# Partition order of the image rows: from (row, channel) to (half of a block, channel, row), with loads of two adjacent rows

**Profiler page.** The page is one execution under the profiler, slowest core; times in us unless marked ns, Lnnn a source line. Parts: engine busy times, 40 slices in busy tenths (PEclk is TensorE's granted clock), DMA queues, the critical chain, the costliest instruction groups (busy, mean ns, idle before and its releaser), DMA issues.

```text
span 496.2 us, 7957 instructions; the slowest of 8 cores (468.8 to 496.2 us)
## 1 busy us (share of the span) xinstructions
PE 367.2 (74%) x2819; PEld 231.7 (47%) x2819; DVE 313.0 (63%) x518; ACT 308.3 (62%) x300; POOL 39.0 (8%) x50
## 2 busy tenths in 40 slices
PE   0565756658075530779997699999986888999994
PEld 0122322323032220347774466789954555566773
DVE  1687988577188888796575077575465455475740
ACT  0665566565367258946873489696574656678632
POOL 1432221000000253300000000000000000000000
PEclk9879697999689965699999899999999998999998
DMA  3789998999994000087998999977899999977546
GB/s 132 224 252 216 209 231 233 188 221 254 234 244 118 2 1 1 0 124 135 143 157 148 152 179 187 154 174 141 176 244 228 237 238 226 271 261 234 159 110 178
DMA packets 52695, 87.04 MB, mean 175 GB/s; under 512 B 6192, under 2 KB 14768, under 8 KB 52656
## 3 DMA queue, kind: packets, MB, share of 16 engines
q1 hardware_dynamic: 24768, 36.19, 41.1%
q10 hardware_dynamic: 27888, 50.35, 36.7%
HBM read 52.95 MB, written 33.55 MB: 174 GB/s over the span
## 4 chain that ended last, share of the span: by engine, by line
DMA 48%; PE 22%; issue 10%; DVE 8%; ACTq 5%; ACT 3%; POOL 2%; SPq 2%; DVEq 0%; POOLq 0%
DMA out<-work 24%; DMA xs<-x 24%; PE sums L861 21%; ACTq L796 4%; ACT work L790 1%; POOL pyr L650 1%; DVE work L373 1%; DVE x_top L525 1%; ACTq L702 1%; DVE x_top L552 1%; DVE work L377 1%; SPq L342 1%; PE sums L806 1%; SPq L331 1%; DVE x_top L543 1%
## 5 line engine op out<-in xcount | busy, mean ns | idle before, releaser
L861 PE MATMUL sums<-x_top,w_high 128*64 128x512 f16 x1530 | 198.1, 383 | 22.6 <-DVE x_top L552 11.7
L861 PEld LDWEIGHTS sums<-x_top,w_high 128*64 128x64 f16 x1530 | 122.2, 110 | 73.8 <-issue 32.4
L790 ACT ACTIVATE work<-sums,small 128x2048 f32<-128x2048 f32 (+3 forms) x35 | 67.3, 1923 | 70.5 <-DMA out<-work 43.1
L861 PE MATMUL sums<-x_top,w_low 128*64 128x512 f16 x765 | 110.8, 383 | 0.0
L726 ACT ACTIVATE work<-xs,small 128x1024 bf16<-128x1024 f32 (+1 forms) x48 | 68.6, 1429 | 55.3 <-DMA xs<-x 40.7
L806 PE MATMUL sums<-work,matrix 128*64 128x512 f32 x64 | 39.9, 710 | 66.5 <-DVE work L377 64.6
L525 DVE TENSOR_TENSOR x_top<-xs,x_top 128x1024 f16<-128x1024 f32 (+1 forms) x33 | 56.4, 1708 | 39.8 <-ACT x_top L757 39.7
L373 DVE TENSOR_TENSOR work<-xs 128x1024 f32<-128x1024 f32 x32 | 49.5, 1546 | 43.5 <-DMA xs<-x 43.3
L861 PEld LDWEIGHTS sums<-x_top,w_low 128*64 128x64 f16 x765 | 62.4, 110 | 23.4 <-issue 1.5
L525 DVE TENSOR_TENSOR x_top<-pyr,x_top 128x1024 f16<-128x1024 f32 x16 | 19.6, 1226 | 64.3 <-ACT x_top L757 64.3
L757 ACT CAST x_top<-xs 128x2048 f16<-128x2048 f32 (+1 forms) x32 | 47.0, 1468 | 13.6 <-issue 9.5
(11 more groups left out here) (130 smaller groups left out, 300.9 us busy)
## 6 DMA issues: line engine op xcount, KB each, us to landing
out<-work ACTq DMA_DIRECT2D x116, 256.0 KB, 15.3
xs<-x SPq DMA_DIRECT2D x104, 256.0 KB, 21.4
xs<-x ACTq DMA_DIRECT2D x64, 256.0 KB, 21.2
xs<-x SPq DMA_DIRECT2D x64, 128.0 KB, 15.3
out<-work ACTq DMA_DIRECT2D x8, 192.0 KB, 9.0
out<-work ACTq DMA_DIRECT2D x8, 128.0 KB, 2.2
out<-work ACTq DMA_DIRECT2D x8, 64.0 KB, 8.8
w_raw<-w_rows SPq DMA_DIRECT2D x1, 192.0 KB, 23.4
```

Of the source, the lines that this page charges most:

```text
L790: nc.scalar.activation(out_tile(j)[:, 0:count], sums[:, bank:bank + count, :], ACT.Identity, bias=out_bias, scale=out_scale).then_inc(out_ ...
L861: mm = nc.tensor.matmul(sums[half_m, NB * (j % 2) + i, :], weights[:, kx, half_m], rows[part][:, kx + PAD - 1:kx + PAD - 1 + W], start=(kx ...
```

**Old kernel.**

- time, median of 2 runs: 497.01 us (493.68 to 500.35)
- the profiled execution: 497.78 us; span of its slowest core 496.2 us
- spans of the 8 cores: 468.8 to 496.2 us
- busy, share of the span: PE 74%, DVE 63%, ACT 62%, POOL 8%
- DMA: 87.04 MB in 52695 packets, mean 175 GB/s
- chain that ended last: DMA 48%, PE 22%, issue 10%, DVE 8%, ACTq 5%, ACT 3%

**Reference program.**

```python
# x: (8, 32, 512, 512) float32
x = x + wavelet_pyramid(group_norm(x, G=16))   # 3 levels; each replaces the top-left region's quarter by
                                               # its 3x3 [1,2,1]x[1,2,1]/16 blur, taken at every second pixel
x = x + conv3x3(group_norm(x, G=16), L1_conv_weight) + L1_conv_bias   # 32 -> 32 channels, zero padding
```

**Modification.** The partition becomes 64 h + 2 c + e for row 2 h + e of channel c: the half of the block, then the channel, then the row in the half. One DMA now loads one half of one block (64 partitions, 128 KB): two adjacent rows of each channel, which are 4 KB in one piece in the input, where a DMA took one row (2 KB pieces) of four blocks to 32 partitions (256 KB). In the first pass SyncE issues the lower half (4 DMAs for each group instead of 2) and ScalarE the upper (4 instead of 2); in the second pass SyncE issues 8 for each group instead of 4, half as large. For the groups with only the right half of the columns the pieces stay 1 KB. The stores keep their number and size, and read every second partition of a half. The constant matrices, the weights and the bias are reordered to match, with one more column (`first`) with which the edge terms of block 0 are added on 64 partitions instead of 32.

```diff
+def channel_row(p):
+    return p % (P // 2) // 2, p // (P // 2) * 2 + p % 2
+
+def row_parts(r):
+    return slice(P // 2 * (r // 2) + r % 2, P // 2 * (r // 2) + P // 2, 2)
...
-        def slot_rows(r, first, count, left=0):
-            return xs_blocks[C * r:C * r + C, NB * first:NB * (first + count), PAD + left:]
-        x_rows = x.rearrange("c (b t) w -> c b t w", t=Q)
+        def load_group(queue, g, at, left, landed, halves=(0, 1)):
+            for b in range(NB):
+                for half in halves:
+                    row = Q * (NB * g + b) + 2 * half
+                    queue.dma_start(xs[HALF * half:HALF * half + HALF, at, b, PAD + left:], x[:, row:row + 2, left:]
+                                    ).then_inc(landed, 16)
...
-                for r in LOWER_ROWS:
-                    sp.dma_start(slot_rows(r, first % SLOTS, end - first), x_rows[:, unit_blocks(first, end), r, :]
-                                 ).then_inc(xs_in[first % SLOTS], 16)
+                load_group(sp, g, g % SLOTS, 0, xs_in[g % SLOTS], (0,))
...
-                for r in ROW_ORDER:
-                    sp.dma_start(slot_rows(r, slot(first), end - first, left),
-                                 x_rows[:, unit_blocks(g, g + end - first), r, left:]).then_inc(raw_in[slot(first)], 16)
+            for n in range(KEPT, G):
+                sp.wait_ge(low_ready, n - SLOTS + FIRST_SPLITS)
+                load_group(sp, ORDER[n], slot(n), WQ if ORDER[n] < GT else 0, raw_in[slot(n)])
...
-            def load_upper(first, end):
-                for r in UPPER_ROWS:
-                    act.dma_start(slot_rows(r, first % SLOTS, end - first), x_rows[:, unit_blocks(first, end), r, :]
-                                  ).then_inc(xs_in[first % SLOTS], 16)
...
+                if g >= 1 and g + SLOTS - 1 < G:
+                    act.wait_ge(squared, g)
+                    act.wait_ge(h_ready[0], g)
+                    act.wait_ge(top_kept, min(g, GT))
+                    load_group(act, g + SLOTS - 1, (g - 1) % SLOTS, 0, xs_in[(g - 1) % SLOTS], (1,))
...
-                add_edge(pyr[0:C, 0, cols], edge[0:C, l:l + 1])
+                add_edge(pyr[0:HALF, 0, cols], row_edge[0:HALF, l:l + 1])
...
-                    act.dma_start(rows, out_tile(j)[C * o:C * o + C, of]).then_inc(out_stored[j % 3], 16)
+                    act.dma_start(rows, out_tile(j)[row_parts(o), of]).then_inc(out_stored[j % 3], 16)
```

More of the change, by code:

```diff
@@ L28 @@
 SLOTS = 6
-UNIT = 1
 H_SLOTS = (4, 3, 2)
@@ L35 @@
 ROW_ORDER = (0, 2, 1, 3)
-LOWER_ROWS, UPPER_ROWS = (0, 1), (2, 3)
+def channel_row(p):
+    return p % (P // 2) // 2, p // (P // 2) * 2 + p % 2
+def row_parts(r):
+    return slice(P // 2 * (r // 2) + r % 2, P // 2 * (r // 2) + P // 2, 2)
 def matrices(C):
     p = np.arange(P)
-    same_c = p[:, None] % C == p[None, :] % C
-    row, to = p[:, None] // C, p[None, :] // C
+    c, r = channel_row(p)
+    same_c = c[:, None] == c[None, :]
+    row, to = r[:, None], r[None, :]
     middle = ((row == 0) & (to == 0)) | ((row == 2) & (to == 1))
@@ L46, in matrices @@
     carry = same_c * ((row == 3) & (to == 0)) / 16
-    pick = p[:, None] == p[None, :] % C // 2 * 2
-    group = p % C // 2
-    same = group[:, None] == group[None, :]
+    pick = p[:, None] == c[None, :] // 2 * 2
+    same = c[:, None] // 2 == c[None, :] // 2
     eye = p[:, None] == p[None, :]
[L51 to L57, removed]
+    centre = same_c & ((row + to // 2 * 2) % Q - to % 2 == 1)
     half = P // 2
-    return np.concatenate([blur[:, :half], carry[:, :half], pick, same, eye, centre.reshape(P, P)], 1).astype(np.float32)
+    first = (r == 0)[:, None]
+    return np.concatenate([blur[:, :half], carry[:, :half], pick, same, eye, centre, first], 1).astype(np.float32)
 FIRST_COLUMNS = 2 * P
@@ L67, in weight_rows @@
     C = weight.shape[1]
[L68 to L74, removed]
+    rows = np.zeros((2, C, 2, 3, 2, C, 2), weight.dtype)
+    for half in range(2):
+        for e in range(2):
+            for window in range(2):
+                for s in range(2):
+                    ky = (2 * half + e + 2 * window) % Q - s
+                    if 0 <= ky < 3:
+                        rows[half, :, e, :, window, :, s] = np.transpose(weight[:, :, ky, :], (1, 2, 0))
     return rows.reshape(P, 3, P)
@@ L132, in pyramid_conv @@
         pick_w, same_w, eye, centre = (matrix[:, P * i:P * i + P] for i in range(1, 5))
+        first_row = matrix[:, 5 * P:5 * P + 1]
         h1_size = H_SLOTS[1] * NB * LW[1]
@@ L242, in pyramid_conv, with xs_need, raw_need @@
         seed, half, root, power, bound1, biases = (col(44 + n) for n in range(6))
-        edge, corner = col(50, LEVELS), col(53)
+        edge, row_edge, corner = col(50, LEVELS), col(53, LEVELS), col(56)
         LAST_LEFT, BLURRED_LEFT, BLURRED, LAST_COLUMN = 0, GT, 2 * GT, 2 * GT + G
         SQUARED_LEFT, SQUARED = 0, GT
-        xs_blocks = xs[:].rearrange("p s b w -> p (s b) w")
-        def slot_rows(r, first, count, left=0):
-            return xs_blocks[C * r:C * r + C, NB * first:NB * (first + count), PAD + left:]
-        x_rows = x.rearrange("c (b t) w -> c b t w", t=Q)
[L257 to L272, removed]
+        def load_group(queue, g, at, left, landed, halves=(0, 1)):
[4 more added lines that the diff above has]
+                                    ).then_inc(landed, 16)
+        def xs_need(g):
+            return xs_in[g % SLOTS], 16 * 2 * NB * (g // SLOTS + 1)
+        def raw_need(n):
+            return raw_in[slot(n)], 16 * 2 * NB * ((n - KEPT) // SLOTS + 1)
         def ring_tile(rings, s):
@@ L333, in _ @@
             sp.dma_start(matrix[:, 0:FIRST_COLUMNS], mats[:, 0:FIRST_COLUMNS]).then_inc(taps_in, 16)
-            for first, end in UNITS:
-                if first == G - 8:
+            for g in range(G):
+                if g == G - 8:
                     load_constants()
[L337 to L340, removed]
-                for r in LOWER_ROWS:
-                    sp.dma_start(slot_rows(r, first % SLOTS, end - first), x_rows[:, unit_blocks(first, end), r, :]
-                                 ).then_inc(xs_in[first % SLOTS], 16)
[L345 to L348, removed]
-                for r in ROW_ORDER:
-                    sp.dma_start(slot_rows(r, slot(first), end - first, left),
-                                 x_rows[:, unit_blocks(g, g + end - first), r, left:]).then_inc(raw_in[slot(first)], 16)
+                if g >= SLOTS:
+                    sp.wait_ge(h_ready[0], g - SLOTS + 1)
+                    sp.wait_ge(squared, g - SLOTS + 1)
+                    sp.wait_ge(top_kept, min(g - SLOTS + 1, GT))
+                load_group(sp, g, g % SLOTS, 0, xs_in[g % SLOTS], (0,))
+            for n in range(KEPT, G):
+                sp.wait_ge(low_ready, n - SLOTS + FIRST_SPLITS)
+                load_group(sp, ORDER[n], slot(n), WQ if ORDER[n] < GT else 0, raw_in[slot(n)])
             for s in range(3):
@@ L404, in _ @@
                 dst = h_rows(0, g)
-                v.wait_ge(*xs_need[g])
+                v.wait_ge(*xs_need(g))
                 if g >= H_SLOTS[0]:
@@ L633, in _ @@
             for i in range(GT):
-                g.wait_ge(*xs_need[i])
+                g.wait_ge(*xs_need(i))
                 nc.gpsimd.tensor_copy(x_top[:, NB * i:NB * i + NB, PAD:], xs[:, i % SLOTS, :, PAD:PAD + WQ]
@@ L646, in _ @@
             link(ins)
-            link(nc.gpsimd.tensor_scalar(corner, edge[:, 2:3], E0[2], None, ALU.mult))
+            g.wait_ge(matrices_in, 16)
+            link(nc.gpsimd.tensor_scalar(row_edge, edge, first_row, None, ALU.mult))
+            link(nc.gpsimd.tensor_scalar(corner, row_edge[:, 2:3], E0[2], None, ALU.mult))
             def add_edge(to, scalar):
@@ L672, in _ @@
                 cols = slice(PAD + (LW[l + 1] if l < 2 else 1), PAD + LW[l])
-                add_edge(pyr[0:C, 0, cols], edge[0:C, l:l + 1])
-            add_edge(pyr[0:C, 0, PAD:PAD + 1], corner[0:C]).then_inc(edged, 1)
+                add_edge(pyr[0:HALF, 0, cols], row_edge[0:HALF, l:l + 1])
+            add_edge(pyr[0:HALF, 0, PAD:PAD + 1], corner[0:HALF]).then_inc(edged, 1)
             g.wait_ge(part_squared, PARTS)
@@ L698, in take @@
                 nc.scalar.copy(level_out(l, i), blur_sums(l, i)).then_inc(level_ready[l], 1)
-            def load_upper(first, end):
-                for r in UPPER_ROWS:
-                    act.dma_start(slot_rows(r, first % SLOTS, end - first), x_rows[:, unit_blocks(first, end), r, :]
-                                  ).then_inc(xs_in[first % SLOTS], 16)
             act.dma_start(first_x[:], x[:, 0, 0:2]).then_inc(first_in, 16)
-            for first, end in UNITS:
-                if end <= SLOTS:
-                    load_upper(first, end)
+            for g in range(SLOTS):
+                load_group(act, g, g % SLOTS, 0, xs_in[g % SLOTS], (1,))
             act.wait_ge(shift_ready, 1)
             for g in range(G):
[L711 to L718, removed]
```

(7 more changed lines are left out.)

**After the run.** Change in run time: -1.4%.

The changed kernel took 490.39 us (median of 11 runs) beside 503.15 us for the kernel before (median of 10); the ratio is 0.986, 95% interval 0.980 to 0.993. Ratios here leave out the executions in which the cores of one die (0 to 3 or 4 to 7) ran slow or which took over 1.5% more than the fastest of their kernel (more of them with the kernel before), so they are not the quotients of the medians. The profiled execution took 488.74 us. The whole moved little, but both stages moved by more, in opposite directions.

| kernel | convolution starts, us: median of 8 cores (range) | its matmuls, first to last, us: median (range) |
|---|---|---|
| before | 208.0 (204.4 to 217.0) | 269.7 (258.0 to 281.4) |
| changed | 219.3 (217.0 to 221.2) | 256.4 (256.0 to 257.5) |

The account below looks back on a forecast made before the run. Loads were taken to bound the first pass and TensorE's matmuls the second. Reads -10 us, completions and issues +4 us, the rest about 0: 497 - 6 gives 491, put at 492 us, range 474 to 514.

Parts of the forecast that it names:

- The first pass is bound by the loads: First pass, to about 165 us: loads set the pace, DMA busy 0.81 at 193 GB/s; VectorE, ScalarE and GpSimd wait.
- The reads get 6 to 8% faster from 4 KB pieces, -10 us: Load-bound 150 us: two adjacent rows read as 4 KB against 2 KB make reads 6 to 8% faster, -10 us.
- Completions and ScalarE's 64 more issues give back 4 us: First pass: completions of added loads and ScalarE's 64 more issues, 0.45 us each, mostly fit its idle time; +4 us.
- The second pass gains 1 us at most: Second pass: faster transfers gain 1 us at most, hidden behind matmuls, and about as much is lost to 104 more loads.
- ScalarE paces the first pass at 5.5 us a group: First pass, slower side: four issues plus squares and copies exceed 4.8 us a group; about 512 us; slower by over 2%: 0.28.

**Why the total came out as forecast and the terms did not.**

The forecast was 492 us (474 to 514), and 490.39 us was measured. That the total fits is luck: two errors, one in each pass, cancelled. The cause of the outcome is this. In the first pass the change gives ScalarE four issues a group instead of two, and dearer ones; they set the pace, and the convolution starts 11 us later (208.0 to 219.3 us). In the second pass the transfers move more bytes a second at a lower share of the DMA engines (193 to 215 GB/s, mean of the cores), ScalarE hardly waits for stores any more, and the matmuls take 13 us less (269.7 to 256.4 us). In the experiments such a gain comes mainly from which partitions a load writes. With this alone changed in the kernel before, each load writing 32 partitions at stride two instead of 32 neighbours, and the matching reorder of matrices, weights and stores left out (work and bytes are the same), the kernel took 466.08 us, 0.938 of the kernel before (0.929 to 0.948). The changed kernel's own loads write 64 neighbours. That destination was not tested alone, but with 128 KB loads at stride two in its place the kernel took the same time (490.81 us).

- **The first pass is bound by the loads: right for the kernel before, and no longer so for the changed one.** VectorE waited 34.8 us for loads before and 5.3 us after. The pass got no shorter, because ScalarE then set the pace: its four issues take 2.63 us of a round of 5.45 us, and its issues are 19% of the chain that ended last where they had been 5%.
- **The reads get 6 to 8% faster from 4 KB pieces, -10 us: the wrong mechanism.** The 4 KB pieces made no longer packets: the profile counts 37888 packets of 2 to 8 KB before and after, where joined rows would have saved 10752. With the new order and DMAs of the same 128 KB, but each from single rows in 2 KB pieces, the kernel took 490.81 us, with the convolution starting at 220.5 us (219.3 with 4 KB pieces) and taking 256.3 us (256.4). The piece is worth nothing in the time. The slower rate with 1 KB pieces, from which the forecast inferred it, was a comparison of two stretches of one kernel with different work in them.
- **Completions and ScalarE's 64 more issues give back 4 us: mis-sized, the step that failed most.** The issues were priced at 0.45 us each and weighed against the engine's total idle time. They took 0.622 us in the median (0.449 us with the same 128 KB to 32 neighbours), and they stand in order between waiting for VectorE and squaring the next group, so they lengthen each round. In the new order with single-row loads, from two issues of 256 KB a group to four of 128 KB, the start of the convolution moved from 195.6 to 220.5 us: 25 us. With two a group in the first pass alone, and the second pass of the changed kernel, it started at 196.0 us and the whole took 468.81 us. Both errors together, in this pass: -6 us forecast, +11 us measured.
- **The second pass gains 1 us at most: wrong by 12 us by the medians, by more on the slowest core** (281.4 to 256.7 us). The forecast itself had read some 20 us of idle TensorE there, and then dropped them as hidden behind matmuls. They were not hidden: ScalarE waited 43.1 us for output tiles still being stored (slowest core; 14 to 44 us over the cores), and TensorE waits for ScalarE two batches later. Afterwards that wait was 2.8 us (0 to 4.4). In the 140 us that begin 40 us after the first matmul, the mean of the eight cores rose from 193 to 215 GB/s while the DMA share fell from 0.97 to 0.92. With the new order and otherwise the loads of before the pass took 260.5 us; with the stores left as they were and only the loads' destination changed, 258.3 us, with 5 to 26 us of waits for stores. So cheaper loads let the stores through, and strided stores are not needed for it; whether they add something was not separated.
- **ScalarE paces the first pass at 5.5 us a group, named as the strongest way to the other side: it happened**, at 5.45 us a group. It did not make the kernel slower, as the second pass gave 13 us back.
- **The size of the DMAs** has a part of its own, smaller than that of the order. In the order of before, cut in two, the kernel took 478.5 us, 0.965 of before (0.949 to 0.982): 5 us in the first pass and 4 us in the second, by the medians of the cores in the longest of its four executions. In the new order the second pass took 260.5 us with 256 KB loads and 256.3 with 128 KB, but the changed kernel's second pass took 259.1 us when it began 23 us earlier, so these last microseconds cannot be put down to the size alone.

Why the spread helps stays open. It is a matter of the SBUF side: the source pieces, their order and the size of each DMA were the same in the kernels compared. In 20 to 140 us the mean of the eight cores was 222 GB/s with 32 neighbouring partitions, 246 with stride two and 248 with stride four, at DMA shares of 0.95, 0.98 and 0.96. The Trainium skill, in "SBUF — State Buffer", section "Door 1: The DMA port swizzle", makes a DMA's bandwidth depend on how many of 16 ports its partitions reach, and by its map 32 neighbours and 32 partitions at stride two within a half both reach eight. By that map alone the order should have changed nothing; the runs show 466 against 498 us, and the measurement decides. For stride four, which reaches all sixteen by the map, the runs show 463.15 us, hardly more of a gain than stride two. Which of the DMA engines meet at one place in SBUF at the same moment was not observed.

**What to carry to other kernels.**

When loads bind, try the partitions that one DMA writes before its source pieces: 32 rows spread at stride two or four cost a longer issue and moved 10 to 12% more bytes a second here than 32 neighbours. Count the packets before hoping for longer ones: here two adjacent rows that go to two partitions stayed two packets. Price added DMA issues on a computing engine inside its round for one group, not against its total idle time, and at the issue cost of the new access pattern. And when an engine waits for stores while loads share the DMA engines, the idle time of TensorE that follows from it can be won by making the loads cheaper.

**What was not expected of the hardware.**

- The same 256 KB, 2 KB pieces, landed at 246 to 248 GB/s instead of 222 only by the choice of the partitions written (mean of eight cores, 20 to 140 us).
- An issue by ScalarE took at least 318 ns to 32 neighbouring partitions, 600 ns with the 32 at stride two (both with 2 KB pieces), and 536 ns for two adjacent rows to 64 partitions. The stores show the same, at the same number and size: their shortest issue went from 322 to 496 ns when they read every second partition.
- Cutting 256 KB loads in two made the first pass 5 us shorter in the order of before, though the shortest issue took as long for the half (318 ns) as for the whole (317 ns).
- At about the same rate (215 and 211 GB/s, mean of eight cores, 20 to 140 us) the DMA engines were busy for 0.92 of the time with two adjacent rows to 64 neighbouring partitions, and for 0.81 with single rows to 32 at stride two, 128 KB in both.
